# Edge attention layer: one gather table, output bias in f32, expert chunks dealt differently over the edge rounds

### What does this kernel compute?

```python
x = x + L0_gnn(layernorm(x)); x = x + L0_ffn(layernorm(x)); x = x + L1_gnn(layernorm(x))
x = x + L1_ffn(layernorm(x))          # below; Nc = 2048, 4 heads, 4 experts

h = (x @ W_gat).reshape(M, HEADS, NUM_EXPERTS)
a_src = (h * att_src).sum(-1)
a_dst = (h * att_dst).sum(-1)
e = leaky_relu(a_src[src] + a_dst[dst], 0.2)          # over edges and one loop per node
ee = exp(e - segment_max(e, dst)[dst])
denom = segment_sum(ee, dst)
alpha = ee / (denom[dst] + 1e-16)
agg = segment_sum(h[src] * alpha[:, :, None], dst) + b_gat
scores = _layernorm(agg, ln_gamma, ln_beta).reshape(M, HEADS, NUM_EXPERTS).mean(1)
topk_s, topk_i = top_k(scores, 2)
w = softmax(topk_s)
for ei in range(NUM_EXPERTS):
    g = where(topk_i == ei, w, 0.0).sum(-1)
    hh = gelu(x @ W1[ei] + b1[ei])
    out = out + g[..., None] * (hh @ W2[ei] + b2[ei])
```

### What was edited?

Four things change in the edge layer.

1. There is one table in memory instead of two. The destination gathers read the whole row of 24 numbers (before: a row of 8 in a table of its own, which also held a bound). The bound of a destination is worked out again in every round, with one more VectorE operation.
2. The output bias is multiplied in f32 from one row. Before, VectorE split it into three bf16 parts in 8 operations ahead of the first chunk, and the bias product was one bf16 pass.
3. One expert chunk stands ahead of the rounds, chunks 1 and 2 stand in rounds 0 and 1, and chunks 3 to 6 go in halves into rounds 2 to 9. The exponentials of the own and last rows move from behind chunk 0 to behind round 0's exponential.
4. Chunk 7 goes into the second block: its first expert ahead of the root on ScalarE, the second between root and exponential, the others behind.

```diff
-EDGE_TOP, EDGE_MIX = 8, 4
+EDGE_TOP, EDGE_MIX = 8, 5
...
-            sp.dma_start(B2, b2.rearrange("e d -> (e d)").unsqueeze(0).to_broadcast([PARTS, E * D])
-                         ).then_inc(w_in, 16)
+            sp.dma_start(B2[:], b2.rearrange("e d -> (e d)").unsqueeze(0)).then_inc(w_in, 16)
...
-                sp.dma_start(src_table.rearrange("(p t) c -> p t c", p=P), rows[:]).then_inc(table_out, 16)
-                sp.wait_ge(steps, S_DSTROW)
-                sp.dma_start(dst_table.rearrange("(p t) c -> p t c", p=P), dstrow[:]).then_inc(table_out, 16)
-                sp.wait_ge(table_out, 32)
-                sp.dma_start(lastrow[:], src_table[N - 1:N, :].to_broadcast([P, CAT])).then_inc(last_in, 16)
+                sp.dma_start(table.rearrange("(p t) c -> p t c", p=P), rows[:]).then_inc(table_out, 16)
+                sp.wait_ge(table_out, 16)
+                sp.dma_start(lastrow[:], table[N - 1:N, :].to_broadcast([P, CAT])).then_inc(last_in, 16)
...
-                            last = pe.matmul(at, ones[:], B2_part[:, e * D:(e + 1) * D], start=False, stop=True)
+                    last = pe.matmul(at, ones[:], B2[:, e * D:(e + 1) * D], start=False, stop=True)
...
-                experts_chunk(0)
-                with pe.Fori(1, EARLY) as q:
-                    experts_chunk(q)
+                experts_on_pe(pe, 0)
                 pairs = read_pairs(pe)
 
                 def pair(k, mixed):
                     for par in par_:
-                        if isinstance(k, int) and par == 0:
-                            experts_chunk(EARLY)
-                        if mixed:
-                            experts_chunk(EARLY + 1 + k, halves[par])
+                        if isinstance(k, int):
+                            experts_on_pe(pe, 1 + par)
+                        elif mixed:
+                            experts_on_pe(pe, k + 2, halves[par])
...
-                experts_chunk(0)
-
-                for w, ready in ((w_own, S_OWN), (w_last, S_LAST)):
-                    act.wait_ge(steps, ready)
-                    act.activation(w[:], w[:], ACT.Exp).then_inc(act_done, 1)
-                with act.Fori(1, EARLY) as q:
-                    experts_chunk(q)
+                experts_on_act(act, 0)
                 pairs = read_pairs(act)
 
                 def pair(k, mixed):
                     for par in par_:
-                        act.wait_ge(scored, 3 * (2 * k + par) + 3)
-                        act.activation(wt[:], e2[:], ACT.Exp).then_inc(weighed, 1)
+                        act.wait_ge(scored, 4 * (2 * k + par) + 4)
+                        act.activation(wt[:], below[:], ACT.Exp).then_inc(weighed, 1)
                         if isinstance(k, int) and par == 0:
-                            experts_chunk(EARLY)
-                        if mixed:
-                            experts_chunk(EARLY + 1 + k, halves[par])
+                            for w, ready in ((w_own, S_OWN), (w_last, S_LAST)):
+                                act.wait_ge(steps, ready)
+                                act.activation(w[:], w[:], ACT.Exp).then_inc(act_done, 1)
+                        if isinstance(k, int):
+                            experts_on_act(act, 1 + par)
+                        elif mixed:
+                            experts_on_act(act, k + 2, halves[par])
...
-                pool.wait_ge(table_out, 32)
+                pool.wait_ge(table_out, 16)
...
-                    dve.tensor_tensor(e1[:], fs[:, :, HE:SRC], fd[:, :, 0:H], ALU.add).then_inc(scored, 1)
-                    dve.wait_ge(scored, 3 * r + 1)
+                    dve.tensor_tensor(e1[:, :, 0, :], fs[:, :, HE:SRC], fd[:, :, SRC:CAT], ALU.add).then_inc(scored, 1)
+                    dve.tensor_tensor(e1[:, :, 1, :], fd[:, :, SRC:CAT], aall[:].unsqueeze(1).to_broadcast([P, TOP, H]),
+                                      ALU.add).then_inc(scored, 1)
+                    dve.wait_ge(scored, 4 * r + 2)
...
+            @block.tensor
+            def _(pe):
+                experts_on_pe(pe, LAST)
+
             @block.scalar
             def _(act):
+                experts_on_act(act, LAST, range(0, 1))
                 act.wait_ge(s_steps, S_VAR)
                 act.activation(sd[:], var[:], ACT.Sqrt).then_inc(s_act, 1)
+                experts_on_act(act, LAST, range(1, 2))
                 act.wait_ge(s_steps, S_SOFT)
                 act.activation(soft[:], keep[:], ACT.Exp, scale=1.0 / H).then_inc(s_act, 1)
+                experts_on_act(act, LAST, range(2, E))
...
+                    if t == CT * LAST:
+                        dve.wait_ge(y_moved, E * LAST + e + 1)
```

More of the change, by code:

```diff
@@ L577, in make_pairs @@
                     dve.wait_ge(most_known, 1)
-                    p.did(dve.tensor_scalar(pairs_f[:, 0:1], most[:, 0:1], 7.0, 2.0 * EDGE_TOP * (EDGE_MIX + 1), ALU.add,
+                    p.did(dve.tensor_scalar(pairs_f[:, 0:1], most[:, 0:1], 7.0, 2.0 * EDGE_TOP * EDGE_MIX, ALU.add,
                                             ALU.max))
@@ L1363, in _, with edge_attention @@
                 join(H * CHUNKS - 1)
-def edge_attention(kit, name, xnT, keys_dram, count_dram, w, ffn, tables, out):
+def edge_attention(kit, name, xnT, keys_dram, count_dram, w, ffn, table, out):
     nc, T, D, N = kit.nc, kit.T, kit.D, kit.N
@@ L1385, in edge_attention @@
     CAT = HE + 2 * H
-    SRC, DST = HE + H, 2 * H
+    SRC = HE + H
     HALF = T // 2
@@ L1390, in edge_attention @@
     VAL = H * G
-    src_table, dst_table = tables
     w1, b1, w2, b2 = ffn
@@ L1397, in edge_attention @@
     hidden_bank = [kit.bank[b] for b in (0, 1, 6, 7)]
-    EARLY = 3
+    LAST = T // CT - 1
     MIX = EDGE_MIX
-    assert MIX == T // CT - EARLY - 1
+    assert MIX == LAST - 2
     halves = range(0, E // 2), range(E // 2, E)
@@ L1409, in edge_attention @@
     keys_in = sem("keys_in")
-    w_in, b2_steps, hidden, activated, projected, y_moved = (
-        sem(n) for n in ("w_in", "b2_steps", "hidden", "activated", "projected", "y_moved"))
+    w_in, consts_made, hidden, activated, projected, y_moved = (
+        sem(n) for n in ("w_in", "consts_made", "hidden", "activated", "projected", "y_moved"))
     with ExitStack() as own:
@@ L1416, in edge_attention @@
         rows = sb("rows", [P, T, CAT])
-        dstrow = sb("dstrow", [P, T, DST])
+        bound = sb("bound", [P, T, H])
         am, aall = sb("am", [P, H]), sb("aall", [P, H])
-        counts_r, counts = sb("counts_r", [T, P]), sb("counts", [P, T])
+        counts = sb("counts", [P, T])
         lastrow = sb("lastrow", [P, CAT])
@@ L1424, in edge_attention @@
         W1, W2, B1 = sb("W1", [P, E, F]), sb("W2", [P, U, D]), sb("B1", [P, U])
-        B2_part, ones = sb("B2_part", [PARTS, E * D], BF16), sb("ones", [PARTS, P], BF16)
+        B2, ones = sb("B2", [1, E * D]), sb("ones", [1, P])
         hs, Y = sb("hs", [P, HS, CT * P]), sb("Y", [P, E, T * D])
         keys = sb("keys", [P, COLS])
-        iota_i, iota = sb("iota_i", [P, P], I32), sb("iota", [P, P])
+        iota = sb("iota", [P, P])
         zero = sb("zero", [P, HALF * VAL], BF16)
@@ L1440, in edge_attention @@
         from_src = [sb(f"fs{i}", [P, TOP, CAT]) for i in par_]
-        from_dst = [sb(f"fd{i}", [P, TOP, DST]) for i in par_]
-        e1, e2, wt = sb("e1", [P, TOP, H]), sb("e2", [P, TOP, H]), sb("wt", [P, TOP, H])
+        from_dst = [sb(f"fd{i}", [P, TOP, CAT]) for i in par_]
+        e1, e2 = sb("e1", [P, TOP, 2, H]), sb("e2", [P, TOP, 2, H])
+        below, wt = sb("below", [P, TOP, H]), sb("wt", [P, TOP, H])
         vals = sb("vals", [P, TOP, H, G])
@@ L1445, in edge_attention @@
         hot_hi = sb("hot_hi", [P, TOP, T])
+        iota_i, counts_r = hot_lo[0][:, 0, :].bitcast(I32), hot_lo[1][0:T, 0, :]
         spreads = [sb(f"spread{i}", [P, TOP, T, VAL]) for i in par_]
-        room = spreads[1][:].rearrange("p j t v -> p (j t v)")
-        B2 = room[0:PARTS, 0:E * D]
-        B2_h = room[0:PARTS, E * D:E * D + E * D // 2].bitcast(BF16)
         heads = lambda a: a.rearrange("p t (h e) -> p t h e", h=H)
@@ L1463, in leaky_less @@
                 s.settle()
-        S_IOTA, S_ROWS, S_DSTROW, S_OWN, S_LAST = 5, 8, 12, 15, 18
-        B2_SPLIT = 10
+        S_IOTA, S_ROWS, S_OWN, S_LAST = 5, 8, 14, 17
+        CONSTS = 2
         FOLDED = COLS // 2
@@ L1474, in read_pairs @@
             n = 2 * less + both
-            return engine.value_load(kit.pairs_i[0:1, n:n + 1], min_val=MIX + 1 + both - less, max_val=MOST[both] - less)
+            return engine.value_load(kit.pairs_i[0:1, n:n + 1], min_val=MIX + both - less, max_val=MOST[both] - less)
         def load_all(sp):
@@ L1485, in load_all, with experts_on_pe, project @@
             sp.dma_start(B1[:], b1.rearrange("e (h f) -> f (e h)", f=P), allow_slow_non_contiguous=True).then_inc(w_in, 16)
-            sp.dma_start(B2, b2.rearrange("e d -> (e d)").unsqueeze(0).to_broadcast([PARTS, E * D])
-                         ).then_inc(w_in, 16)
```

(68 more changed lines are left out.)

### What did one profiled run look like?

How to read it: one execution, slowest core, us unless ns; L and a number is a source line. 1 busy time by engine, 2 the same in 40 slices (tenths; PEclk the granted TensorE clock), 3 DMA queues, 4 the chain that set the end, 5 groups by cost and what they waited for, 6 DMA issues and landing times. The chain is left out here.

```text
span 2179.5 us, 30902 instructions
## 1 busy us (share of the span) xinstructions
PE 1867.7 (86%) x11819; PEld 1149.6 (53%) x11819; DVE 1705.0 (78%) x4149; ACT 1100.4 (50%) x1227; POOL 219.6 (10%) x235
## 2 busy tenths in 40 slices
PE   2799999978999951999999998999899949999750
PEld 2466666646788851444444444444444435666430
DVE  6888889985999957788897889777988772477568
ACT  5434333423111125888878886888788724333100
POOL 0000000000000000000000000000000005267750
PEclk8799999986999975999999999999999959999875
DMA  4667776611000000400120002000000020000111
GB/s 82 145 149 158 154 167 164 148 39 39 21 21 21 2 9 25 168 20 20 33 85 20 20 26 86 25 20 20 11 21 29 1 66 8 3 6 6 7 5 39
DMA packets 63009, 113.78 MB, mean 52 GB/s; under 512 B 16460, under 2 KB 41108, under 8 KB 56599
## 3 DMA queue, kind: packets, MB, share of 16 engines
q0 software_dynamic: 10752, 35.14, 10.1%
q1 hardware_dynamic: 49814, 60.00, 8.6%
q10 hardware_dynamic: 2304, 16.78, 1.9%
HBM read 119.59 MB, written 25.85 MB: 67 GB/s over the span
## 5 line engine op out<-in xcount | busy, mean ns | idle before, releaser
L1208 ACT ACTIVATE ha_pos_act<-ha_p,t_steep_c 128x1024 fp8e4<-128x1024 f32 x608 | 674.2, 1145 | 166.3 <-PE bank L1350 162.4
L1350 PE MATMUL bank<-ha_pos_act,t_VH 128*128 128x512 fp8e4 x1216 | 363.8, 381 | 60.8 <-DVE ha_pos_act L1234 60.5
L1336 PE MATMUL bank<-t_VH,ha_adjT 128*128 128x408 bf16 x1024 | 362.3, 354 | 0.0
L1336 PE MATMUL bank<-t_VX,ha_adjT 128*128 128x408 bf16 x1024 | 344.3, 336 | 0.0
L667 PE MATMUL bank<-t_V,da_pos 128*128 128x387 bf16 x1024 | 336.9, 329 | 4.8 <-DVE da_neg L495 4.8
L667 PE MATMUL bank<-t_V,da_neg 128*128 128x387 bf16 x1024 | 338.0, 330 | 0.0
L1223 DVE TENSOR_SCALAR ha_pos_dve<-ha_p,t_neg_c 128x1024 fp8e4<-128x1024 f32 x416 | 311.9, 750 | 5.9 <-DMA ha_p<-p_rows 4.5
L1350 PE MATMUL bank<-ha_pos_dve,t_VH 128*128 128x512 fp8e4 x832 | 248.3, 380 | 11.5 <-DVE ha_pos_dve L1234 11.5
L1234 DVE TENSOR_TENSOR ha_pos_act<-ha_pos_act,ha_adjT 128x256 int32<-128x256 int32 x608 | 253.7, 421 | 2.1 <-DMA ha_adjT<-adjT_dram 2.1
L1350 PEld LDWEIGHTS bank<-ha_pos_act,t_VH 128*128 128x128 bf16 x1216 | 116.8, 97 | 165.3 <-DVE ha_pos_act L1234 66.8
L619 ACT ACTIVATE da_adjT<-bank 128x1024 fp8e4<-128x1024 bf16 x128 | 123.7, 1023 | 114.9 <-PE bank L655 114.9
(11 more groups left out here) (304 smaller groups left out, 2470.8 us busy)
## 6 DMA issues: line engine op xcount, KB each, us to landing
t_rows<-in_adj POOLq DMA_DIRECT2D x32, 1024.0 KB, 9.9
adjT_dram<-da_adjT ACTq DMA_DIRECT2D x16, 1024.0 KB, 10.8
ha_p<-p_rows SPq DMA_DIRECT2D x32, 512.0 KB, 3.6
ha_adjT<-adjT_dram SPq DMA_DIRECT2D x64, 256.0 KB, 6.6
digits_dram<-da_digits SPq DMA_DIRECT2D x8, 512.0 KB, 4.1
ffn_digits<-digits_dram SPq DMA_DIRECT2D x8, 512.0 KB, 4.1
x_tiles<-in_x SPq DMA_DIRECT2D x4, 512.0 KB, 6.5
da_srow<-s_row SPq DMA_DIRECT2D x16, 128.0 KB, 8.9
```

The costliest lines, as they stand in the source:

```text
L1208: act.activation(slot[:].rearrange("p a b -> p (a b)"), prow[h % 2][:], ACT.Sigmoid, bias=tab["steep_c"][:, j, h:h + 1], scale=STEEP, satu ...
L1336: last = pe.matmul(kit.bank[4 + k][:, 0:PARTS * H * G1], adjT[q % 2][:, i // 2, j, (i % 2) * P:(i % 2 + 1) * P], cols, start=(j == 0), sto ...
L1350: last = pe.matmul(kit.bank[2 * (h % 2) + i][:], tab["VH_run"][:, (j * H + h) * HCOLS:(j * H + h) * HCOLS + P], slot[:, 2 * i:2 * i + 2, : ...
```

### How fast was the old version?

| | before |
|---|---|
| time, median of 3 (lowest to highest) | 2187.79 (2182.51 to 2190.39) |
| the profiled execution: its time, its span | 2181.31, 2179.5 |
| span: busy PE, DVE, ACT, POOL | 1867.7, 1705.0, 1100.4, 219.6 |
| stretch 1826.6 to 1866.0 (39.40 long): busy PE, DVE, POOL; granted clock | 38.13, 0.55, 14.15; 1.00 |
| stretch 2046 to 2110 (64.00 long): busy PE, DVE, POOL; granted clock | 33.17, 43.33, 48.97; 0.75 |
| rows of the table ready on VectorE; first gather issued | 1795.65; 1804.81 |
| PE starts chunk 0; ACT copies the first expert's output | 1801.35; 1809.74 |
| round 0: scores ready; its exponential | 1827.22; 1866.46 |
| the second block's first work on VectorE; its last loop starts | 2125.43; 2142.22 |

### Faster or slower?

New time over old: 0.9839, so faster.

The changed kernel takes 2152.85 us (median of 4, 2152.34 to 2153.97) against 2189.09 us before (median of 4 on the same chip, 2182.51 to 2192.54): a ratio of 0.9839, with a 95% interval of 0.9814 to 0.9863. The profiled execution took 2152.34, its span is 2150.5.

What follows compares the result with a forecast made beforehand. The prediction took GpSimd's gathers to bound the rounds. It summed -45 (rounds end earlier) + 3 (TensorE's clock) + 6 (second block) = -36 us, so 2152 us, 8 times in 10 between 2138 and 2172.

Steps and rivals of the forecast that it cites:

- That the gathers set the pace, and stalled for want of an exponential: Rounds: GpSimd's gathers bound them, 21.9 us a round; GpSimd idles 48.2 us for indices because exponentials queue behind chunks on ScalarE.
- Gathers 6 us earlier through one table and no bias split: Start of the rounds: without second table and bias split, gathers and chunk 0 start 4 to 6 us earlier; 6 taken.
- 9 us of idle GpSimd left of 48.2, as chunks 1 and 2 still hold up rounds 1 and 2: Early rounds: the 34.5 us wait vanishes, 9 us idle stays; with the earlier gathers, rounds end about 6 + 39 = 45 us earlier.
- Nearly 3 us per chunk for the f32 bias: TensorE's chunks: 16 two-part f32 bias products add nearly 3 us each chunk; a mixed round goes from 18.4 to 19.8 us.
- 3 us for TensorE's clock in the rounds: Late mixed rounds: TensorE at 19.8 us is close to 21.9 and its clock was not full; 3 us of gain taken off.
- 4 us at the root and 2 at the exponential in the second block: Second block: ScalarE copies the first expert's output and loads tables before the root; 4 us lost there, 2 at the exponential.
- The feared case: Mixed rounds at half clock, over 30 us each in eight rounds, last chunk delaying scores by 20: about 2215 us; slower 0.04.

### Why was the prediction right?

The main cause: before, round 0's exponential stood on ScalarE behind expert chunks 1 and 2, so VectorE could not make the indices of round 2 and GpSimd, whose gathers pace the rounds, stood still for 34.5 us, and for 13.8 more one round later. The change puts one chunk ahead of the rounds. With the old deal of the chunks (three ahead of the rounds, none in the second block) put back on the changed kernel it took 2204.39 us, 51.5 more, and GpSimd waited 72.8 us for indices instead of 13.8; with the new deal as the only change, the kernel before took 2146.23 instead of 2190.77.

- **That the gathers set the pace, and stalled for want of an exponential.** Right, as these two runs show. The forecast let the gathers run without a gap from round 2 on; before, it was from round 3 on, since round 3's gathers were the ones that waited the 13.8. The alternative, that the earlier start of gathers and chunk 0 made the gain, is out: with the old deal put back the gathers still started early, at 1798.54, and the gain was gone.
- **Gathers 6 us earlier through one table and no bias split.** Right: from the rows ready to the first gather it was 9.16 us before (1795.65 to 1804.81) and is 2.63 after (1796.92 to 1799.55), 6.5 less. Chunk 0 starts 1.40 after the rows are ready instead of 5.70, 4.3 less. Two runs agree: with the new deal and a bf16 bias pass the kernel took 2146.23 on two tables and 2140.10 on one, and both waited 5.0 for indices.
- **9 us of idle GpSimd left of 48.2, as chunks 1 and 2 still hold up rounds 1 and 2.** Right in kind: the 34.5 us wait is gone and the gathers of rounds 3 and 4 wait. But they wait 13.8. This is the term that was mis-sized, mainly through the next one.
- **Nearly 3 us per chunk for the f32 bias.** Too small. The forecast took the bias product for one more part of an ordinary f32 product (0.18 us), but it goes from 0.15 to 0.41 us, so 16 of them add 4.2 us to a chunk, and a mixed round takes 20.49 us, not 19.8. Chunks 0 to 2 stand ahead of the exponentials of rounds 0 to 2; of the 12.5 us that these three chunks grow by, 8.8 reached the indices, for with the bias in one bf16 pass the wait was 5.0. That kernel took 2140.10 us, 12.75 less: with the clock's part told below, the f32 bias eats up to a quarter of what the deal brings. The forecast judged this cost only against the 21.9 us of a round's gathers, where it does hide.
- **3 us for TensorE's clock in the rounds.** The size held by luck, the reason did not. The granted clock was 1.00, the upper of its two levels (2.4 GHz), from 1885 to 1985, where TensorE was busy for all of 100 us, and still 1.00 and busy throughout to 2051, past the last mixed round's experts. What was lost is in the gathers themselves: GpSimd's 192 took 259.5 us with the gaps between them (101.2 + 99.1 + 28.3 + 30.9), 3.6 more than before (99.4 + 97.2 + 28.3 + 31.0). With the new deal alone, on two tables, they took 258.7; with one table under the old deal, 257.7. Each is one execution; by them neither part alone makes the 3.6, and the longer destination rows are not the whole of it. By what means they get slower stays open.
- **4 us at the root and 2 at the exponential in the second block.** The sum was right, the split not: VectorE's wait grew by 2.3 us at the root (0.36 to 2.65) and 4.5 at the exponential (0.44 to 4.97). By the trace, while ScalarE loaded two tables and took the root, TensorE had nothing to do for 2.88 us, and from 2103.4 its granted clock was 0.50, the lower level (1.2 GHz), to the end of the chunk. A group of four product parts, 0.71 us for the first expert, then took 1.22, and the second expert came about 2.5 us later by it (three groups in 5.62 us instead of 3.15). The forecast had no clock term here.
- **The feared case,** mixed rounds at half clock, did not come: the clock there was 1.00.

The rounds ended 36.0 us earlier (2111.25 to 2075.28), where the forecast's terms make 42 (45 less 3). The sum from the traces is -6.5 - 34.4 + 3.6 + 6.9 = -30.4 us; the table rows were ready 1.3 later (1795.65 to 1796.92), which makes -29.1, and the spans differ by 29.0 (2179.5 to 2150.5). The medians differ by 36. The profiled execution of before, at 2181.31, is one of its quickest: eight others on another occasion had a median of 2190.77, from 2181.87 to 2195.47. So some 7 of the 36 us lie in a scatter of the kernel before that its trace does not hold; where they arise stays open. That the forecast of -36 came within a microsecond of the median is this luck: against the traces it was 7 us too hopeful, 5 of them in the waits for indices. The way and the mechanism do not hang on it.

### What carries over to other kernels?

When a pipeline's slow engine stands still only at its start, look for a tiny operation that an engine working in program order has queued behind bulk work: here two exponentials of 0.23 us each held the gathers up for 48 us. Price added work in the stretch where nothing hides it, not in the steady state: the same 4 us per chunk were free in the later rounds, and cost 8.8 us of waits for indices in the first three chunks and about 2 us in the last. And when bulk work is put beside a chain of short steps, the table loads and the clock that it brings along go onto that chain.

### What did the runs show of the hardware?

An f32 product with a single row on each side (1x128 by 1x128) took 0.41 us from start to start, and an f32 product over all 128 rows about 0.32 (0.64 for two, 1805.07 to 1805.71); the bf16 product of the same single row took 0.15. Here fewer rows did not make the product shorter. The Trainium skill, in "FP8 and Floating Point Precision", TensorE Precision Notes, has a true FP32 product take four passes through the array; the trace records two parts for each f32 product and one for a bf16 one, and a ratio of 2.7 in time. The trace so agrees that f32 takes more than one pass, but shows neither four parts nor a factor of four.

A switch of ScalarE's function cost 1.3 us: the copy of the first expert ended at 2098.25, the load began at 2098.27, and the root ran at 2099.57. The Trainium skill, in "ScalarE: Activation LUTs", What ACT_TABLE_LOAD costs, gives about 1283 ns for the load, which this trace shows as 1.28 us, and a drain that brings a switch to about 2.66 us, which does not appear here.
